# The second attention of a three-layer block: next strip's preparation laid out differently, its solver on GpSimd

## The diff under test

The layer norm statistics and scaling of a row tile become a step of their own (`b_rows`), laid at the end of quarter 0 (first tile) and in quarter 1 (second tile), with `bxt` in two buffers; only transposes and their copies stay in quarter 3. The norms of the next strip take 5 steps instead of 8, so that the solver's steps begin at step 5 of quarter 1, in groups of 2 (the last three groups of 3), where they began with quarter 2 in groups of 3. The solver's steps `so` run on GpSimd, with a semaphore of their own. The DMA issues `fs` and `fl`, with the waits ahead of them, go from SyncE to ScalarE. For the first strip the solver starts two steps before the third block of units. In the last strip the output groups stand at steps 2, 4 and 6.

```diff
@@ -795,11 +796,14 @@
     return group
 
 
+def b_rows(k):
+    return [("bst", k), ("bsq", k), ("brs", k), ("bnm", k)]
+
+
 def b_prep(k):
-    steps = [[("bst", k), ("bsq", k), ("brs", k), ("bnm", k)], [("btp", k, 0), ("bev", k, 0)],
-             [("btp", k, 1), ("bev", k, 1)]]
-    if k + 1 < 2 * BS:
-        steps[2].append(("bxl", k + 1))
+    steps = [[("btp", k, 0), ("bev", k, 0)], [("btp", k, 1), ("bev", k, 1)]]
+    if k + 2 < 2 * BS:
+        steps[1].append(("bxl", k + 2))
     return steps
 
 
@@ -809,16 +813,16 @@
 
 def b_norms(s):
 
-    steps = [[("g", s, 0), ("gc", s, 0), ("dg", s, 0)], [("g", s, 1), ("gc", s, 1), ("dg", s, 1)],
-             [("g", s, 2), ("gc", s, 2), ("dg", s, 2)], [("g", s, 3), ("gc", s, 3), ("dg", s, 3)],
-             [("nk", s), ("nn", s), ("ts", s, 0), ("ts", s, 1)], [("ts", s, 2), ("ts", s, 3), ("ei", s)],
-             [("dt", s), ("dl", s)], []]
-    return steps
-
-
-def b_solver(s, per):
-
-    steps = [[("so", s, k) for k in range(k0, min(31, k0 + per))] for k0 in range(0, 31, per)]
+    pair = lambda a, b: [("g", s, a), ("gc", s, a), ("dg", s, a), ("g", s, b), ("gc", s, b), ("dg", s, b)]
+    return [pair(0, 1), pair(2, 3), [("nk", s), ("nn", s), ("ts", s, 0), ("ts", s, 1)],
+            [("ts", s, 2), ("ts", s, 3), ("ei", s)], [("dt", s), ("dl", s)]]
+
+
+def b_solver(s, counts):
+
+    ends = list(itertools.accumulate(counts))
+    assert ends[-1] == 31
+    steps = [[("so", s, k) for k in range(k1 - c, k1)] for k1, c in zip(ends, counts)]
     steps[-1] = steps[-1] + [("ft", s), ("fs", s)]
     return steps
 
@@ -856,7 +860,7 @@
 
 def attn_b_plan():
 
-    plan = [("bxl", 0)] + [("wl", u) for u in range(RU)] + [("tl", 0), ("tl", 1)]
+    plan = [("bxl", 0), ("bxl", 1)] + [("wl", u) for u in range(RU)] + [("tl", 0), ("tl", 1)]
     plan += [("ol", o) for o in range(4)] + [("ow", 0), ("ow", 1)]
 
     def lay(*columns):
@@ -865,33 +869,43 @@
                 if m < len(c):
                     plan.extend(c[m])
 
+    plan.extend(b_rows(0) + b_rows(1))
     lay(b_prep(0) + b_prep(1))
     lay([b_unit(n) for n in range(8)], [[]] * 4 + b_beta(0))
-    lay([b_unit(8 + n) for n in range(8)], b_norms(0))
-    lay([b_unit(16 + n) for n in range(8)], b_solver(0, 4))
+    lay([b_unit(8 + n) for n in range(8)], b_norms(0) + b_solver(0, [4, 3, 4, 4, 4, 4, 4, 4])[:2])
+    lay([b_unit(16 + n) for n in range(8)], b_solver(0, [4, 3, 4, 4, 4, 4, 4, 4])[2:] + [b_rows(2), b_rows(3)])
     lay(b_prep(2) + b_prep(3), b_corner(0)[:1])
     for s in range(BS):
         units = [[b_unit(SU * (s + 1) + 8 * i + n) for n in range(8)] for i in range(3)] if s + 1 < BS else [[], [], []]
         outs = [b_out(o) for o in range(8 * (s - 1), 8 * s)] if s > 0 else []
         for j in range(4):
             i = 4 * s + j
-            more, extra = [[] for _ in range(8)], [[] for _ in range(8)]
+            more, extra = [], []
             dense = units[j] if j < 3 else outs
             if s == BS - 1:
-                dense = {0: [[]] * 6 + outs[:2], 1: [[]] * 2 + outs[2:5], 2: [[]] * 2 + outs[5:8], 3: []}[j]
+                own = {0: [], 1: [outs[0], outs[1]], 2: outs[2:5], 3: outs[5:8]}[j]
+                dense = [[] for _ in range(8)]
+                for m, group in zip((2, 4, 6), own):
+                    dense[m] = group
             if j == 0 and s > 0:
                 more = b_turn(s - 1)
             if j == 0 and s == 0:
                 more = [[], b_corner(0)[2], b_corner(0)[3]] + b_beta(1)
             if s + 1 < BS:
+                solver = b_solver(s + 1, [2] * 11 + [3] * 3)
                 if j == 1:
-                    more = b_norms(s + 1)
+                    more = b_norms(s + 1) + solver[:3]
                 if j == 2:
-                    more = b_solver(s + 1, 3)[:8]
+                    more = solver[3:11]
                 if j == 3:
-                    more = b_solver(s + 1, 3)[8:] + b_corner(s + 1)
-                    if s + 2 < BS:
-                        extra = b_prep(2 * s + 4) + b_prep(2 * s + 5) + b_beta(s + 2)
+                    more = solver[11:] + b_corner(s + 1)
+            if s + 2 < BS:
+                if j == 0:
+                    extra = [[]] * 7 + [b_rows(2 * s + 4)]
+                if j == 1:
+                    extra = [[]] * 5 + [b_rows(2 * s + 5)]
+                if j == 3:
+                    extra = b_prep(2 * s + 4) + b_prep(2 * s + 5) + b_beta(s + 2)
             if s == 5 and j == 0:
                 plan.extend(rows_group(0))
             lay(dense, more, b_chunk(i), extra)
@@ -906,7 +920,7 @@
 ATTN_B_PLAN = attn_b_plan()
 
 B_CHANNEL = {"b_hp": ("g", "yy", "zz", "tv", "tk", "kw", "sk", "tq", "ax", "qw", "ku", "s0", "s1", "qt"),
-             "b_dn": ("dg", "nn", "ts", "so", "ds"), "b_dc": ("vs", "x", "sm", "w", "o", "rd"),
...
-            if n >= 1:
-                sp.wait_ge(C["b_tp"].sem, 2 * n)
-            sp.dma_start(K.bxt.ap()[:, :], src[n * 128:(n + 1) * 128, :]).then_inc(C["b_xl"].sem, 16)
+            if n >= 2:
+                sp.wait_ge(C["b_tp"].sem, 2 * (n - 1))
+            sp.dma_start(b_ring(K.bxt, n, 2, 1024), src[n * 128:(n + 1) * 128, :]).then_inc(C[f"b_xl{n % 2}"].sem, 16)
...
-        elif kind == "fs":
-        elif kind == "fl":
...
+            s_.wait_ge(C["b_so"].sem, B_AT["so", n, 30])
             if n > 0:
                 s_.wait_ge(C["b_fs"].sem, 32 * n)
             s_.copy(K.bF.ap()[:, :].rearrange("a (c r) -> a c r", c=32),
                     K.bE.ap()[:, :].rearrange("a (r c) -> a c r", c=32)).then_inc(C["b_an"].sem, 1)
+        elif kind == "fs":
+            if n > 0:
+                s_.wait_ge(C["b_fl"].sem, 128 * n)
+            s_.dma_start(K.sol[2][:, :], K.bE.ap()[:, :]).then_inc(C["b_fs"].sem, 16)
+            s_.wait_ge(C["b_an"].sem, B_AT["ft", n])
+            s_.dma_start(K.sol[1][:, :], K.bF.ap()[:, :]).then_inc(C["b_fs"].sem, 16)
+        elif kind == "fl":
+            s_.wait_ge(C["b_fs"].sem, 32 * (n + 1))
+            if n == 0:
+                s_.wait_ge(C["b_az"].sem, 1)
+            if n >= 2:
+                s_.wait_ge(C["b_hp"].sem, B_AT["ax", 4 * (n - 2) + 3])
+            for blk in range(2):
+                for tau in range(2):
+                    a = 64 * tau + 32 * blk
+                    s_.dma_start(b_flat(K.bAt, n, 2)[a:a + 32, :, 32 * blk:32 * blk + 32],
+                                 sF[:, 64 * blk + 32 * tau:64 * blk + 32 * tau + 32, :]).then_inc(C["b_fl"].sem, 16)
+            if n >= 1:
+                s_.wait_ge(C["b_hp"].sem, B_AT["zz", n - 1])
+            for p in range(2):
+                for tau in range(2):
+                    e1 = K.bE1.ap()[64 * p:64 * p + 32, 512 * tau:512 * tau + 512].rearrange("a (q k) -> a q k", k=32)
+                    s_.dma_start(e1, sE[:, 32 * tau + 16 * p:32 * tau + 16 * p + 16, :]
+                                 ).then_inc(C["b_fl"].sem, 16)
...
-        elif kind == "so":
...
@@ -1619,6 +1623,21 @@
             g_.memset(K.bE.ap()[:, :], 0.0)
             g_.drain()
             g_.memset(K.bE.ap()[:, 0:1024:33], 1.0).then_inc(C["b_ei"].sem, 1)
+        elif kind == "so":
+            k = ev[2]
+            if k == 0:
+                g_.wait_ge(C["b_dl"].sem, 16 * (n + 1))
+                g_.wait_ge(C["b_ei"].sem, n + 1)
+            else:
+                g_.wait_ge(C["b_so"].sem, B_AT["so", n, k - 1])
+            si = K.bSI.ap()[:, :].rearrange("a (r c) -> a r c", c=32)
+            e = K.bE.ap()[:, :].rearrange("a (r c) -> a r c", c=32)
+            to = [128, 31 - k, k + 1]
+            tmp = K.btmp.ap()[:, 0:(31 - k) * (k + 1)].rearrange("a (r c) -> a r c", c=k + 1)
+            g_.tensor_tensor(tmp, si[:, k + 1:32, k:k + 1].broadcast_to(to), e[:, k:k + 1, 0:k + 1].broadcast_to(to),
+                            OP.mult)
+            g_.drain()
+            g_.tensor_tensor(e[:, k + 1:32, 0:k + 1], e[:, k + 1:32, 0:k + 1], tmp, OP.add).then_inc(C["b_so"].sem, 1)
         elif kind == "ob":
             q = n // 2 % 4
...
-    K.bxt = P_("bxt", [128, 1024])
+    K.bxt = P_("bxt", [128, 2 * 1024])
     K.bwk = P_("bwk", [128, RU * 1024])
```

More of the change, by code:

```diff
@@ L1 @@
 import contextlib
+import itertools
 import numpy as np
@@ L1001, in b_blocks, with b_flat @@
     return t.ap()[:, w:w + 2048].rearrange("a (r j i w) -> a r j i w", r=2, j=4, w=64)
+def b_flat(t, s, slots):
+    return t.ap()[:, 2048 * (s % slots):2048 * (s % slots) + 2048].rearrange("a (q w) -> a q w", w=64)
 def b_small(K, name, s=0):
@@ L1020, in attn_b_sp @@
     C = K.ch
-    sT, sF, sE = (t.rearrange("q (r k) -> r q k", k=32) for t in K.sol)
-    flat = lambda t, n, slots: t.ap()[:, 2048 * (n % slots):2048 * (n % slots) + 2048].rearrange("a (q w) -> a q w", w=64)
+    sT = K.sol[0].rearrange("q (r k) -> r q k", k=32)
     for ev in ATTN_B_PLAN:
@@ L1047, in attn_b_sp @@
                     sp.dma_start(sT[:, 64 * blk + 32 * tau:64 * blk + 32 * tau + 32, :],
-                                 flat(K.bT, 0, 1)[a:a + 32, :, 32 * blk:32 * blk + 32]
```

(21 more changed lines are left out.)

## The computation

```python
x = x + attn_b(layernorm(x), ...)
# attn_b: k, q, v = short_conv(x @ W.T + b); v = silu(v); beta = sigmoid(x @ Wbeta.T + bbeta)
# k and q are divided by (their norm + 1e-6); b = beta * k; v = beta * v
def step(carry, xs):                       # one chunk of 64 rows, for every head
    W_t, W_avg = carry
    i, Ki, Qi, Vi, Bi = xs
    T = jnp.tril(Bi @ Ki.T, k=-1)
    inv = jnp.linalg.inv(eyeC + T)         # 64x64, unit lower triangular
    Ui = inv @ (Vi - Bi @ W_t)
    W_new = W_t + Ki.T @ Ui
    W_avg_new = coef1 * W_avg + coef2 * W_t + Ki.T @ (Ui * w_i)
    O_i = Qi @ W_avg * a + Qi @ W_t * c + T_mat * (Qi @ Ki.T) @ Ui
    return (W_new, W_avg_new), O_i
# then RMS norm of every head and @ Wout.T + bout
```

## The kernel as it stood

| what | value |
|---|---|
| time, 3 runs: median (lowest to highest) | 3962.79 us (3921.53 to 4263.41) |
| profiled execution | 3912.92 us; span of its slowest core 3911.4 us |
| spans of the 8 cores | 3856.3 to 3911.4 us |
| busy PE / VectorE / ScalarE / GpSimd | 3318.9 / 2233.1 / 1565.1 / 437.9 us (85% / 57% / 40% / 11%) |
| projections of attention B, L1187 | 3072 matmuls, 719.2 us busy |
| solver steps on VectorE, L1506 and L1509 | 248 instructions each, 31 per strip |
| first and last solver step | 1823.8 and 3125.0 us into the span |

### Profiler output for the unedited kernel

One profiled execution on the slowest core, in us unless ns is written; L12 is line 12 of the kernel. 1 busy time (PEld: TensorE's weight loads), 2 busy tenths in 40 slices (PEclk: granted clock), 3 DMA queues, 4 the chain that ended last, 5 costly groups with the idle time before them and its releaser, 6 DMA issues.

```text
span 3911.4 us, 76251 instructions; the slowest of 8 cores (3856.3 to 3911.4 us)
## 1 busy us (share of the span) xinstructions
PE 3318.9 (85%) x26716; PEld 2325.7 (59%) x26716; DVE 2233.1 (57%) x4199; ACT 1565.1 (40%) x2510; POOL 437.9 (11%) x1077
## 2 busy tenths in 40 slices
PE   4999999999857898958769797979798974589899
PEld 3776777667534343536657676868676764434344
DVE  1335553345438987825455555656474743588786
ACT  1332333233238766612333232323233320687564
POOL 0011111111101111101001111111111100011110
PEclk7899999999979999979879898999898987799999
DMA  7223333233431111134333444444444334101111
GB/s 229 97 92 95 106 112 103 73 97 103 137 93 38 31 46 42 46 110 130 102 102 110 116 129 131 123 129 121 125 116 131 95 109 148 44 33 57 36 36 57
DMA packets 222529, 374.70 MB, mean 96 GB/s; under 512 B 112184, under 2 KB 137272, under 8 KB 217416
## 3 DMA queue, kind: packets, MB, share of 16 engines
q1 hardware_dynamic: 222152, 369.83, 31.4%
HBM read 315.17 MB, written 54.59 MB: 95 GB/s over the span
## 4 chain that ended last, share of the span: by engine, by line
PE 61%; DVE 12%; DMA 8%; issue 7%; ACT 4%; SPq 4%; DVEq 2%; POOL 0%; ACTq 0%; POOLq 0%
PE pair L439 17%; PE pair L1187 12%; PE pair L2014 8%; PE pair L2003 6%; PE pair L470 6%; PE pair L1140 4%; PE pair L1198 3%; DMA fsc<-s_r 3%; DVE bcnv L1464 2%; DVE bE L1509 1%; DMA s_x<-bres 1%; DVE btmp L1506 1%; DVE bytes L2112 1%; DVEq L1508 1%; PE pair L455 1%
## 5 line engine op out<-in xcount | busy, mean ns | idle before, releaser
L439 PE MATMUL pair<-alnT,aw 128*128 128x256 f32 x3072 | 718.2, 393 | 37.9 <-ACT arel L530 37.1
L1187 PE MATMUL pair<-blnT,bwk 128*128 128x256 f32 x3072 | 719.2, 389 | 8.6 <-ACT bcnv L1331 3.8
L439 PEld LDWEIGHTS pair<-alnT,aw 128*128 128x128 f32 x3072 | 598.6, 197 | 153.3 <-issue 70.4
L1187 PEld LDWEIGHTS pair<-blnT,bwk 128*128 128x128 f32 x3072 | 579.2, 193 | 98.3 <-issue 14.9
L2003 PE MATMUL pair<-xq,w1q 128*128 128x512 bf16 (+2 forms) x2560 | 490.9, 350 | 13.0 <-DVE gbuf L2050 13.0
L2014 PE MATMUL pair<-w2q,qbuf 128*128 128x512 fp8e4 x2048 | 466.3, 383 | 9.0 <-ACT qbuf L2180 9.0
L2003 PEld LDWEIGHTS pair<-xq,w1q 128*128 128x128 fp8e4 x2560 | 260.1, 102 | 236.3 <-issue 51.5
L1464 DVE SCALAR_TENSOR_TENSOR bcnv<-braw,bconv,bcnv 128x256 f32<-128x256 f32 x448 | 218.8, 488 | 299.8 <-ACT bcnv L1331 270.1
L2014 PEld LDWEIGHTS pair<-w2q,qbuf 128*128 128x128 bf16 x2048 | 202.1, 99 | 248.8 <-issue 19.4
L1198 PE MATMUL pair<-bwo,bOT 128*128 128x256 f32 x1024 | 259.9, 412 | 10.6 <-DMA bwo<-bWout 5.8
L1330 ACT ACTIVATE braw<-pair,bbias 128x256 f32<-128x256 f32 x192 | 90.7, 473 | 404.6 <-PE pair L1187 401.9
(11 more groups left out here) (215 smaller groups left out, 3918.2 us busy)
## 6 DMA issues: line engine op xcount, KB each, us to landing
bwk<-bWkqv SPq DMA_DIRECT2D x192, 512.0 KB, 3.7
tin<-fw SPq DMA_DIRECT2D x128, 512.0 KB, 4.6
bwo<-bWout SPq DMA_DIRECT2D x32, 1024.0 KB, 5.8
rbuf<-s_x SPq DMA_DIRECT2D x64, 256.0 KB, 2.8
xt<-s_x SPq DMA_DIRECT2D x30, 512.0 KB
aw<-aWqkv SPq DMA_DIRECT2D x24, 512.0 KB, 14.0
axt<-x_in SPq DMA_DIRECT2D x16, 512.0 KB, 3.5
ares<-x_in SPq DMA_DIRECT2D x32, 256.0 KB, 2.8
```

The source lines that it names most:

```text
L439: mm = t.matmul(bank(K, b)[:, 0:AW], w[:, m, k, :], a_lnT(K, s)[:, k, :], start=(k == 0), stop=(k == 7))
L1187: mm = t.matmul(b[:, 0:WB], w[:, k, :], lnT[:, k, :], start=(k == 0), stop=(k == 7))
```

## Measured

The kernel now needs 1.3% less time.

The changed kernel took 3900.94 us against 3931.24 us (medians of all 20 runs of each). In some runs the cores of a die show a lower granted clock and take longer, so the ratio is taken from the others: 0.9874, 95% interval 0.9844 to 0.9905. That is 1.3% faster, some 49 us, within 2%, where 2.5% was forecast. In the profiled executions the slowest core's span went from 3911.4 to 3868.4 us and the mean span of the eight cores from 3889.2 to 3855.5 us.

What follows compares the result with a forecast made beforehand. TensorE was taken to bound attention B wherever it is fed. About 170 us from shorter waits and returning clock, less about 70 us given back, took 100 us off about 3925 us: 3830 us predicted, range 3760 to 3925 us.

Steps and rivals of the forecast that it cites:

- the sum: Whole kernel: about 170 us gained, about 70 us given back, so 100 us off a base of about 3925 us.
- the clock: TensorE in attention B: clock lost in stretches of waiting comes back, some 3 us a strip.
- the row tiles: Attention B: with layer norm statistics ready a quarter or more ahead, most of TensorE's 105.1 us of waits goes.
- The reason given for them: Row tiles' waits, 105.1 us: their norm steps stand behind solver steps, both in VectorE's order.
- VectorE's first operation of a chunk: Attention B: two thirds of TensorE's 70.0 us wait goes, as VectorE loses 62 solver instructions a strip.
- GpSimd's cost: Solver steps on GpSimd: 37 us a strip, with gaps about 50 us, so it just fits.
- The rival that GpSimd needs twice the time of plain additions for strided operands: Tail copies pace the projections, some 20 us net a strip, about 4060 us; slower by over 2% has 0.10.
- ScalarE's hold: ScalarE, issuing eight loads, evicts nothing for some 12 us; costs 8 to 10 us a strip, about 70 us.

## Review

### Why the prediction had the direction and missed the size

The forecast was 100 us less, in a range of 3760 to 3925 us. The time came inside that wide range, and the gain was a little under half of the forecast: some 49 us by the ratio 0.9874, 34 us by the mean spans of the cores, 29 us in attention B (1555.6 to 1526.2 us, mean of the cores). The main cause of what was measured: the solver's 31 steps a strip leaving VectorE is what pays, and nearly half of what the change would otherwise have given is lost again because ScalarE now issues the solver's stores and loads ahead of a copy that TensorE needs. With the solver put back on VectorE and all else as changed, attention B took 1630.2 us instead of 1526.2 us, so the move is worth 104 us there. With stores and loads put back on SyncE it took 1499.3 us: 27 us less than the changed kernel's 1526.2 us, and 56 us less than the 1555.6 us before.

The step that failed is the sum. It gave back 70 us in one term, where 109 us of new waits came up; it credited 21 us for the clock, of which some 2 us came; and it took 102 us for the row tiles, of which 83 us came. Beside the sum, the reason given for the row tiles' waits was wrong.

**The waits that were to go did go.** The forecast took about 102 us for the row tiles' layer norm and 47 us for VectorE's first operation of a chunk. On one core (core 3 in both traces) the first fell from 102.9 to 20.2 us, the second from 81.0 to 38.1 us: 83 and 43 us. The first term was too large by some 19 us, since two waits near the start of attention B, up to 14.5 us long, have no earlier work to stand beside and stay.

**The reason given for them was only half right.** The forecast said that the tiles' norm steps stand behind solver steps in VectorE's order, and stop costing time when laid ahead. With the solver moved to GpSimd in the old order, and nothing else, the tiles' 16 waits came to 141.2 us, against 138.3 us before: the solver steps were not what held them. Laying the steps ahead does remove the wait (18.3 us are left), but with the solver started early and still on VectorE it made attention B slower, 1590.4 against 1555.6 us. Waits for the solver's result (48.3 us), the convolution's buffers (29.4 us), the residual's addition (23.0 us) and the norms' copies (18.0 us) took its place, and TensorE's busy time rose by 38 us (mean of the cores, 1299.4 to 1337.8 us). Moving the solver alone gave 33 us of the whole kernel. The parts need each other: together, with SyncE issuing, they gave 56 us in attention B, where the order alone cost 35. The order shifts work to where VectorE is full, and only without the solver has VectorE room for it.

**GpSimd's cost was well sized.** From two rows of plain additions the forecast had 37 us a strip. GpSimd was busy for 427.0 us in the stretch against 167.2 us before (core 3), 32 us more for each of eight strips. One strip's steps took 56.6 us, from the data's arrival at 2287.4 us to the last step's end at 2343.9 us, against the 50 us forecast. They fitted no worse than on VectorE: ScalarE, which makes the first copy of the result, waited 45.4 us in all for the last step (55.1 us before; core 3). The rival that GpSimd needs twice the time of plain additions for strided operands fell: that would have been some 74 us busy a strip, and 32 us were measured.

**ScalarE's hold was foreseen; what else came up was not.** Forecast: 12 us of no evictions a strip, 70 us given back in all. Measured: seven holds of 13.1 us on average (92.0 us in all on the slowest core, 16.8 us the longest), and on core 3 71.1 us of waits at beta's product and 7.1 us at the transposes. This term is right. On top came 18.3 us of waits for the copies of the norms' products and 12.5 us more at the convolution's buffers. These 31 us had no term in the sum. The first come from the row steps laid ahead: ScalarE takes a square root for them and stands in wait for VectorE's statistics, just ahead of those copies. With the row steps put back into the last quarter (and SyncE issuing) the wait for the copies was 2.0 us, with them ahead 17.9 us. For the second no cause was separated out.

**The clock did not come back.** The forecast credited 3 us a strip, 21 us in all. TensorE's busy time in attention B was 1300.4 us before and 1298.9 us after (mean of three cores), so some 2 us. Each hold brings the idle time back in one piece, and the granted clock is low with it: 0.76 over 30 us around a hold, against 0.73 over 30 us in such a stretch of the kernel before. Of its two levels, 2.4 and 1.2 GHz, the lower one was granted for a part of that window (0.55 from 2380 to 2387 us); beta's product takes 4.96 us behind 13.4 us of idle time, an output product 6.58 us where one at full clock takes 3.65 us. The holds alone don't explain it: with SyncE issuing, the same three cores were busy for 1301.2 us, and TensorE waited 9 us a strip for the loaded block instead.

The terms as measured are thus -83, -43, -2 and +109 us, a sum of -19 us against the -100 us forecast; attention B itself shows -29 us. The 10 us between lie ahead of the window of these waits, which starts at 1770 us: the waits for the first strip's two tiles fell there from 35.4 to 23.9 us on core 3.

**What bounds the last quarter now.** Even without the hold the solver's result sets the pace. With SyncE issuing, the corner product waited 63.4 us in all for the loaded block (13.3 us before the change). The row tiles' waits had been hiding this trip: while TensorE stood for the tiles, the stores and loads went on. In one strip of the kernel before (core 3) the last solver step ended at 2363.7 us and the corner product began at 2386.1 us; between them TensorE waited 6.0 us for a tile and only 0.8 us for the block. Taking away one of two waits that run side by side uncovers the other, and the forecast had no term for that. The ScalarE term, of about the same size, stood where it would have been: TensorE waits for 78.2 us in the last quarters at beta's product and the transposes with ScalarE issuing, and for 71.0 us at the corner product and beta's with SyncE. Part of either is the order of the copies: with the transposes' copies laid ahead of the loads, ScalarE still issuing, attention B took 1491.0 us and the corner product waited 46.4 us, the best order that was tried.

### What to carry to other kernels

An engine that evicts should not stand in wait for a transfer in its own order: what matters is less who issues the loads than which copies stand behind them, and copies laid ahead of the issues gave back 35 us here. The same holds for work laid ahead: the row tiles' square root, waiting in ScalarE's order, cost 16 us at the copies behind it. Before crediting a wait that goes, look for what runs beside it, here a trip through DRAM (22 us in one strip, from the solver's last step to the corner product), and credit only the part that sticks out. And give the clock's share back only if the idle time really breaks up: here one wait in each strip took the place of another, and the busy time stayed what it was.

### What the hardware showed that was not expected

VectorE's convolution step, which reads two tensors in SBUF, gets longer while GpSimd works. By form, in two stretches of after, the first beside the solver on GpSimd (2300 to 2340 us), the second without it (2400 to 2440 us); the columns are count, busy us, mean ns and idle time before:

```profile
L1481 DVE SCALAR_TENSOR_TENSOR bcnv<-braw,bconv,bcnv 128x256 f32<-128x256 f32 x21 | 12.9, 616 | 14.1 <-ACT bcnv L1324 12.5
L1524 DVE TENSOR_TENSOR bX<-pair,bVs 128x512 f32<-128x512 f32 x2 | 1.4, 680 | 0.0
```

```profile
L1481 DVE SCALAR_TENSOR_TENSOR bcnv<-braw,bconv,bcnv 128x256 f32<-128x256 f32 x14 | 6.8, 484 | 15.4 <-ACT bcnv L1324 14.4 <-DVE bcnv L1481 0.5
L1524 DVE TENSOR_TENSOR bX<-pair,bVs 128x512 f32<-128x512 f32 x1 | 0.7, 683 | 0.0
```

The convolution's step with both tensors in SBUF takes 616 ns instead of 484 ns; an operation with one operand in PSUM stays at 680 ns. Over the whole run the step's mean rose from 488 to 534 ns, some 21 us for 448 instructions; with the solver back on VectorE and all else as changed it was 492 ns. It also goes the other way: VectorE's 128x512 multiplication of `bAt`, whose operands lie in SBUF too, took the 0.68 us that it takes elsewhere, and GpSimd's addition of 112 columns beside it took 0.90 us (at 2160 us, core 6), where the same strip's other addition of that size took 0.42 us (at 2112 us). The Trainium skill, page "GPSIMD Engine Reference", section "Key points", states that GpSimd shares its SBUF interfaces with VectorE and contends with instructions that have two SBUF inputs; the trace agrees, with 27% on the convolution step, nothing on the operation with an operand in PSUM, and GpSimd's own instruction doubled beside the multiplication.

DMA issues take the issuing engine's time, and in this kernel it is spread over them differently on the two engines. On ScalarE the four `bE` loads of a strip took 0.948 us each at the median (up to 4.569 us), on SyncE in the same order of events 0.488 us (up to 1.897 us; core 6). For the four `bAt` loads ahead of them it is nearer the reverse: 0.589 us (up to 2.083 us) on ScalarE, 0.562 us (up to 5.122 us) on SyncE. Added up, the 64 loads held ScalarE for 73.8 us and SyncE for 72.0 us on core 3, and for 76.2 and 61.0 us on core 0. So ScalarE was dearer in all by 2% and 25%, and not twofold; what counts more is what stands behind the issues. The Trainium skill, page "DMA: Bandwidth & Descriptors", section "Issuing engines are not separate DMA queues", says that issuing from several engines saves only the sequencer's time, "which is usually small relative to the DMA itself". Here that time was not small: in one hold on the slowest core the eight issues ran from 2351.7 to 2364.4 us, longer than the 5.4 us that the store took to land. What makes single issues long was not tried; SyncE issued loads of `bwo` and `bxt` in the same microseconds.
